# One TensorE-bound transformer block on one core: the operations of four engines in new orders

## The chip, the cores and the metric

The kernel runs on one NeuronCore of a Trainium2 chip. The metric is the device time of one execution in microseconds; the data lie in HBM before and after. Lower is better.

## What is computed

A block with adaptive layer norm, in float32, for x of shape (2, 1024, 128). Cut to what matters:

```python
mod = (silu(c) @ wmod).reshape(2, 6, 1, -1)          # shift, scale, gate, twice
h = layernorm(x) * (1 + ca) + sa
x = x + ga * attention(h)                            # 8 heads of 128, rope on q and k, causal softmax
h = layernorm(x) * (1 + cb) + sb
shared = (silu(h @ shared_gate) * (h @ shared_up)) @ shared_down
p = softmax(h @ router); keep the top 2 of 8 experts' weights as coef
routed = sum_e coef[:, e] * ((silu(h @ gate[e]) * (h @ up[e])) @ down[e])
x = x + gb * (routed + shared)
```

## The kernel before, in words

Every large product is made of three: each operand is split into a rounded high part and the low rest (both fp32r), and `product` (L1017 to L1022) adds high by high, high by low and low by high in PSUM. So each operand costs a cast on ACT (high) and a subtraction on DVE or POOL (low).

**Work and names.** There are two batches of eight heads, 16 heads n in all, and each of the five engines walks through its own written list of steps; semaphores alone order one engine against another. A step is a letter and its indices; the letters that count here:

- M, Z, r, Y (batch 0 and the last) or y (the others): statistics on DVE, mean and variance on DVE, the reciprocal root on POOL (L518), and the normalised rows on DVE (L817) or, for y, on POOL (L544), eight 128-row tiles. L i k: TensorE transposes half k of normalised rows i, ACT scales and casts (L624, L628), DVE takes the low part (L876). i = 0, 1 are the two batches ahead of attention, 2, 3 those ahead of the experts.
- Q n c: chunk c of head n's q and k (c = 0 and 2 are q, 1 and 3 are k; 512 columns each). DVE multiplies it by the sine and cosine tables (L833, L834), SP issues two DMAs that swap the halves (L472), a adds them (L523 on POOL, for head 0 L840 on DVE), h casts the high part (ACT, L636), l makes the low part (L528 on POOL, for head 0 L844 on DVE). There are two slots for these, four for head 0.
- P n t, S n t, X n t, I n t, N n t: for row tile t of head n, ACT puts the causal mask into PSUM (L659), TensorE adds the scores, DVE takes the negative row maximum (L850), ACT exponentiates with the row sum (L644), DVE inverts the sum (L855), POOL scales the row (L534). S n t is (t + 1) * 128 columns wide. Two pairs of banks hold the scores, so P n t waits for X n (t - 2).
- T n t u: TensorE transposes up to four blocks of the probabilities (L1034), ACT casts them (L671), DVE takes the low part (L869). V p u: the values of head pair p (ACT L664, DVE L860).
- A n k j: values by probabilities into the output bank; O n k: ACT scales and takes it (L684), POOL adds it to the sum over heads (L554). F b k: TensorE transposes that sum, DVE adds it to the rows (L881).
- E b, J b 0 to 4: router logits and the choice of two experts (DVE, one exponent on ACT). s i: POOL spreads coefficients (L562). U i, C i, H i, D i, q j, B j: for expert pair and half of the tokens i (20 groups; five of them make one half batch j), gate and up products, SiLU on ACT (L695), the gated product (DVE, L940), the coefficients' transpose and product (C, DVE L947; not for i = 0, 5, 10, 15), the split (H: ACT L702, DVE L952), the down product, its scaling on ACT (L706), and the transpose and addition to the rows (B). SP stores after B.
- W 0: the first head's q and k weights are split (ACT L598 and L600, DVE L770). W 2: those of the seven others (ACT, then POOL L510). W 1: the products of value and output weights on TensorE (L1027), W 3: their split (ACT L605, DVE L777). K 0, K 5, K 6: modulation products on TensorE (K 5, L1010) and what DVE makes of them. b: four matmuls that mark two banks (L1106). K 1: a first exponent that loads ACT's table (L609). K 2: SP loads the expert weights, after the last Q and V 7 3. K 3, K 4: their split on ACT and DVE.

**What sets the order.** `STAGE` (L40) is one text for each engine; `written` (L168) yields it for stage n from -2 to 17, where a name without a mark belongs to head n and a mark shifts the head by one. `START`, `PUT` and `LAST` (L74 to L106) hold the steps that don't repeat, and `expert_text` (L114) those of the experts. Q, V, T, L, F, E, C and B are ring units: TensorE fills them into three PSUM banks in turn, and fills one only when DVE has done the third before it. `order` (L178) gives DVE all ring units, and ACT those of V, T and L, in the order in which TensorE fills them, wherever the text has one:

```python
    kinds = {"DVE": RING_STEPS, "ACT": SPLIT_STEPS}.get(engine, "")
    filled = (step for step in written("PE") if step[0] in kinds)
    return [next(filled) if step[0] in kinds else step for step in written(engine)]
```

SP walks through DVE's list and does only its part of Q, K 2 and B: the swaps of a Q are issued behind those of the Qs before it. Each engine is in order: a step that waits holds all behind it.

Of the kernel before, what the change touches and what calls it, by code (L numbers as in the profile page):

```python
# [103 lines left out]
LAST = """
T' 4 1; I' 6; N' 6; I' 7; E 0; T' 5 0; N' 7; J 0 0; J 0 1; A' 0 0; T' 5 1; T' 6 0; T' 6 1; A' 0 1; T' 7 0; A' 0 2; A' 0 3
T' 7 1; O' 0; J 0 2; U 0; J 0 3; A' 1 0; A' 1 1; A' 1 2; A' 1 3; A' 1 4; A' 1 5; A' 1 6; A' 1 7; J 0 4  # L106
s 1; s 2; s 3; s 4; O' 1; F 1 0; U 1; H 0; F 1 1; M 3 0; M 3 1; C 1; Z 3; r 3
"""
BETWEEN = {3: "Y 3 0; Y 3 1", 4: "L 3 0; L 3 1", 5: "J 1 0; E 1; J 1 1; J 1 2", 9: "J 1 3; J 1 4"}
# [4 lines left out]
def expert_text():  # L114
    out = []
    for i in range(GROUPS + 3):
        if i < GROUPS:
            out.append(f"U {i}")
            if i % PAIRS:
                out.append(f"C {i}")  # L120
                if i + PAIRS < GROUPS:
                    out.append(f"s {i + PAIRS}")
        if 0 <= i - 1 < GROUPS:
            out.append(f"H {i - 1}")
        if 0 <= i - 2 < GROUPS:
            out.append(f"D {i - 2}")
            if (i - 2) % PAIRS == PAIRS - 1:
                out.append(f"q {(i - 2) // PAIRS}")
        if i >= 3 and (i - 3) % PAIRS == PAIRS - 1:
            out.append(f"B {(i - 3) // PAIRS}")  # L130
        if i in BETWEEN:
            out.append(BETWEEN[i])
    begun = LAST.replace("\n", ";").replace("; ", ";").split(";")
    return "; ".join(step for step in out if step not in begun)


def steps(text, n):
    for step in text.replace("\n", ";").split(";"):
        if not step.strip():
            continue  # L140
        name, *rest = step.split()
        rest = tuple(map(int, rest))
        if name == "v":
# [1080 lines left out]
```

## Time and profile before

| | us |
|---|---|
| median of 3 runs | 459.06 |
| lowest, highest | 458.96, 459.35 |
| the profiled execution | 458.81 |
| its span, from the first to the last instruction | 457.0 |
| PE busy (matmuls) | 421.3 (92%), x2484 |
| DVE busy | 377.5 (83%), x820 |
| ACT busy | 354.8 (78%), x781 |
| POOL busy | 317.7 (70%), x331 |

PE is TensorE, DVE VectorE, ACT ScalarE, POOL GpSimd, SP SyncE. The profiled execution took 1.8 us more than its span. Busy shares are averages over stages with different limits; a wait is put down to the semaphore that came last. Matmuls overlap in the rows: the next one starts before the end that is shown.

### The profile page before, as it was taken

The numbers are of one execution on the slowest core, as the hardware profiler recorded it, in microseconds if no ns is written. First come the engines' busy times: TensorE is split into PE (matmuls) and PEld (weight loads), VectorE is DVE, ScalarE is ACT, GpSimd is POOL, SyncE is SP. The second block draws the span as 40 slices with busy tenths as digits, with TensorE's granted clock in tenths as the row PEclk, the third lists the DMA queues.
The fourth block names the chain that finished last, engine by engine and source line by source line (L and its number), as shares of the span: only waits on it lengthen the run. The fifth ranks groups of instructions, "written<-read, shape, count | busy, mean of one in ns | idle before, by whom it ended". The sixth has DMA issues, their size and how long they took to land.

```text
span 457.0 us, 7557 instructions
## 1 busy us (share of the span) xinstructions
PE 421.3 (92%) x2484; PEld 363.4 (80%) x2484; DVE 377.5 (83%) x820; ACT 354.8 (78%) x781; POOL 317.7 (70%) x331
## 2 busy tenths in 40 slices
...
DMA packets 16390, 24.02 MB, mean 53 GB/s; under 512 B 2528, under 2 KB 7136, under 8 KB 16352
## 3 DMA queue, kind: packets, MB, share of 16 engines
...
q14 instruction: 18, 0.15, 0.1%
...
## 4 chain that ended last, share of the span: by engine, by line
PE 68%; DVE 10%; POOL 8%; ACT 8%; DMA 3%; issue 2%; SPq 0%; DVEq 0%; ACTq 0%
PE ps L1020 54%; PE ps L1034 13%; POOL turned L523 2%; ACT probsT_hi L671 2%; POOL probs L534 2%; ACT probs L644 2%; DMA swapped<-sin_part 1%; DMA ident<-in_ident_in 1%; POOL q_lo L528 1%; POOL attnT L554 1%; DVE turned L840 1%; ACT ps L659 1%; PE ps L1106 1%; ACT hT L624 1%; DVE probs L940 1%
## 5 line engine op out<-in xcount | busy, mean ns | idle before, releaser
L534 POOL TENSOR_SCALAR probs<-probs,inv_sum 128x128 f32<-128x128 f32 (+7 forms) x128 | 95.7, 751 | 48.5 <-DVE inv_sum L855 48.5
L869 DVE TENSOR_TENSOR probsT_lo<-ps,probsT_hi 128x512 fp32r<-128x512 f32 (+1 forms) x192 | 103.2, 551 | 18.1 <-ACT probsT_hi L671 17.9
L644 ACT ACTIVATE probs<-ps,neg_max 128x128 f32<-128x128 f32 (+7 forms) x128 | 95.5, 746 | 23.4 <-DVE neg_max L850 22.1
L850 DVE TENSOR_REDUCE neg_max<-ps 128x1 f32<-128x128 f32 (+7 forms) x128 | 95.6, 747 | 15.1 <-PE ps L1020 14.8
L1034 PE MATMUL ps<-ident,probs 128*128 128x128 f32 x592 | 95.0, 274 | 5.3 <-DVE probsT_lo L869 1.8
L671 ACT CAST probsT_hi<-ps 128x512 fp32r<-128x512 f32 (+1 forms) x192 | 89.8, 477 | 11.7 <-PE ps L1034 11.7
L1034 PEld LDWEIGHTS ps<-ident,probs 128*128 128x128 f32 x592 | 72.0, 140 | 19.2 <-DVE probsT_lo L869 3.6
L1020 PE MATMUL ps<-k_hi,q_hi 128*128 128x128 f32 (+2 forms) x192 | 76.2, 397 | 11.0 <-ACT ps L659 6.3
L523 POOL TENSOR_TENSOR turned<-turned,swapped 128x512 f32<-128x512 f32 x60 | 77.3, 1289 | 10.1 <-DMA swapped<-sin_part 10.1
L1020 PE MATMUL ps<-k_hi,q_lo 128*128 128x128 f32 (+2 forms) x192 | 67.1, 350 | 0.0
L1020 PE MATMUL ps<-k_lo,q_hi 128*128 128x128 f32 (+2 forms) x192 | 66.9, 349 | 0.0
L659 ACT COPY ps<-mask 128x256 f32<-128x256 f32 (+3 forms) x128 | 56.7, 444 | 4.3 <-DVE wvo_lo L777 0.4
L1020 PE MATMUL ps<-probsT_hi,v_head_hi 128*128 128x512 f32 (+3 forms) x128 | 50.3, 393 | 0.6 <-ACT headT L684 0.6
L1020 PEld LDWEIGHTS ps<-k_hi,q_hi 128*128 128x128 f32 x192 | 37.4, 195 | 16.7 <-ACT ps L659 9.0
L1020 PE MATMUL ps<-probsT_lo,v_head_hi 128*128 128x512 f32 (+3 forms) x128 | 45.9, 358 | 0.0
L1020 PE MATMUL ps<-probsT_hi,v_head_lo 128*128 128x512 f32 (+3 forms) x128 | 45.8, 358 | 0.0
L833 DVE TENSOR_TENSOR sin_part<-ps,tables 128x512 f32<-128x512 f32 x62 | 42.0, 678 | 3.7 <-POOL q_lo L528 3.5
L528 POOL TENSOR_TENSOR q_lo<-turned,q_hi 128x512 fp32r<-128x512 f32 x30 | 38.9, 1296 | 5.1 <-ACT q_hi L636 5.0
L834 DVE TENSOR_TENSOR turned<-ps,tables 128x512 f32<-128x512 f32 x62 | 42.1, 679 | 0.0
L528 POOL TENSOR_TENSOR k_lo<-turned,k_hi 128x512 fp32r<-128x512 f32 x30 | 38.7, 1289 | 3.2 <-ACT k_hi L636 3.1
L1020 PEld LDWEIGHTS ps<-k_hi,q_lo 128*128 128x128 f32 x192 | 37.2, 194 | 3.6
L1020 PEld LDWEIGHTS ps<-k_lo,q_hi 128*128 128x128 f32 x192 | 37.7, 196 | 2.8
...
## 6 DMA issues: line engine op xcount, KB each, us to landing
swapped<-sin_part SPq DMA_DIRECT2D x124, 128.0 KB, 2.3
...
```

The source lines that it names most:

```text
L523: pool.tensor_tensor(turned_at[slot], turned_at[slot], swapped_at[slot], ALU.add).then_inc(rotated_ready, 1)
L528: pool.tensor_tensor(qk_part(n, c, 1), turned_at[slot], qk_part(n, c, 0).bitcast(F32), ALU.subtract).then_inc(qk_ready, 1)
L534: pool.tensor_scalar(probs[:, t % 4, 0:w], probs[:, t % 4, 0:w], inv_sum[:, t:t + 1], 1.0, ALU.mult, ALU.mult).then_inc(probs_ready, 1)
L644: act.activation(probs[:, t % 4, 0:w], score_pair(t)[:, at:at + w], ACT.Exp, bias=neg_max[:, t:t + 1], accum_out=row_sum[:, t:t + 1]).then ...
L659: act.copy(score_pair(t)[:, dst:dst + w], mask[:, BLOCK - w:BLOCK]).then_inc(masked, 1)
L671: act.copy(probsT[t // TPB][0][:, j0:j0 + k, P * (t % TPB):P * (t % TPB + 1)], bank_of(unit)[:, 0:k * P].rearrange("p (j i) -> p j i", i=P ...
L833: dve.tensor_tensor(sin_at[slot], bank_of(unit), sin_sb[:, cols], ALU.mult)
L834: dve.tensor_tensor(turned_at[slot], bank_of(unit), cos_sb[:, cols], ALU.mult).then_inc(ring_done, 1)
L850: dve.tensor_reduce(neg_max[:, t:t + 1], score_pair(t)[:, at:at + (t + 1) * P], AX.X, ALU.max, negate=True).then_inc(max_ready, 1)
L869: dve.tensor_tensor(lo, bank_of(unit)[:, 0:k * P].rearrange("p (j i) -> p j i", i=P), hi.bitcast(F32), ALU.subtract).then_inc(ring_done, 1)
L1020: ins = pe.matmul(dst, lcols(left[a]), rcols(right[c]), start=first and k == 0, stop=last and k == 2, skip_group_check=onto)
L1034: ins = pe.transpose(bank[:, P * j:P * (j + 1)], tile, ident[:])
```

## The change

`STAGE` stays as it is and still gives stages 3 to 5 and 10 to 12. `START`, the short `LAST`, `expert_text` and the shorthand's special cases go; in their place three dictionaries hold a full list of steps for each engine: `FIRST` (all up to stage 3), `CHANGE` (stages 6 to 9) and `LAST` (from stage 13 to the end). The set of steps of every engine is the same as before, 685 on TensorE that issue work, 656 on DVE, 635 on ACT and 314 on POOL. `order` is unchanged. Some waits are made explicit or renamed to hold in the new orders. The diff, cut:

```diff
-HEAD_STEPS = "SXINTAOQahlP"
...
-START = """
-M 0 0; Z 0 0; r 0 0; M 0 1; Z 0 1; r 0 1; K 0; b; W 0; Y 0 0; Y 0 1; L 0 0; L 0 1; Q+ 0; Q+ 1; K 1; P+ 0; P+ 1; Q+ 2; W 2; a+ 0; a+ 1
-h+ 0; l+ 0; h+ 1; l+ 1; Q+ 3; W 1; K 5
-"""
 PUT = {
-    (0, 1, "PE"): "S 1; S 2; S 3; T 0 0; Q+ 0; T 1 0; S 4; Q+ 1; v 0; v 1",
-    (0, 1, "DVE"): "a 2; I 0; S 1; I 1; a 3; l 2; S 2; I 2; l 3; S 3; W 3; T 0 0; I 3; Q+ 0; T 1 0; S 4; I 4; Q+ 1; v 0; v 1",
...
+FIRST = {
+    "PE": """
+b; K 5; L 0 0; L 0 1; Q 0 0; Q 0 1; Q 0 2; W 1; Q 0 3; Q 1 0; Q 1 1; S 0 0; S 0 1; S 0 2; T 0 0 0; S 0 3; V 0 0; Q 1 2
+S 0 4; T 0 1 0; V 0 1; S 0 5; T 0 2 0; T 0 3 0; S 0 6; Q 1 3; T 0 4 0; S 0 7; T 0 4 1; V 0 2; T 0 5 0; S 1 0; T 0 5 1
...
+    "DVE": """
+M 0 0; M 0 1; Z 0 0; Z 0 1; K 0; Y 0 0; W 0; Y 0 1; L 0 0; L 0 1; Q 0 0; Q 0 1; Q 0 2; Q 0 3; a 0 0; a 0 1; a 0 2
+l 0 0; l 0 1; Q 1 0; S 0 0; S 0 1; W 3; I 0 0; a 0 3; S 0 2; Q 1 1; l 0 2; I 0 1; I 0 2; l 0 3; S 0 3; T 0 0 0; V 0 0
+S 0 4; I 0 3; Q 1 2; T 0 1 0; S 0 5; K 6; I 0 4; V 0 1; S 0 6; T 0 2 0; T 0 3 0; I 0 5; Q 1 3; T 0 4 0; T 0 4 1; I 0 6
+S 0 7; V 0 2; S 1 0; T 0 5 0; T 0 5 1; I 0 7; Q 2 0; I 1 0; T 0 6 0; S 1 1; T 0 6 1; T 0 7 0; S 1 2; Q 2 1; I 1 1
...
+    "ACT": """
+W 0; P 0 0; L 0 0; L 0 1; W 2; h 0 0; h 0 1; P 0 1; W 3; X 0 0; P 0 2; K 1; X 0 1; h 0 2; P 0 3; h 0 3; X 0 2; h 1 0
+P 0 4; T 0 0 0; V 0 0; X 0 3; P 0 5; T 0 1 0; V 0 1; X 0 4; P 0 6; h 1 1; T 0 2 0; T 0 3 0; X 0 5; P 0 7; X 0 6
...
+    "POOL": """
+r 0 0; r 0 1; W 2; N 0 0; a 1 0; N 0 1; l 1 0; N 0 2; N 0 3; a 1 1; N 0 4; l 1 1; a 1 2; N 0 5; l 1 2; N 0 6; a 1 3
...
+CHANGE = {
+    "PE": """
+T 5 5 0; S 6 0; V 3 0; V 3 1; T 5 5 1; S 6 1; A 5 0 0; T 5 6 0; Q 7 1; T 5 6 1; A 5 0 1; T 5 7 0; S 6 2; A 5 0 2
+A 5 0 3; Q 7 2; T 5 7 1; S 6 3; L 1 0; A 5 1 0; A 5 1 1; A 5 1 2; T 6 0 0; A 5 1 3; S 6 4; T 6 1 0; S 6 5; A 5 1 4
...
+LAST = {
+    "PE": """
...
+V 7 3; S 15 2; T 14 7 1; A 14 1 0; T 15 0 0; A 14 1 1; L 2 0; S 15 3; T 15 1 0; S 15 4; T 15 2 0; A 14 1 2; A 14 1 3
+A 14 1 4; S 15 5; S 15 6; T 15 3 0; A 14 1 5; A 14 1 6; A 14 1 7; T 15 4 0; L 2 1; S 15 7; A 15 0 0; T 15 4 1; E 0
+T 15 5 0; T 15 5 1; A 15 0 1; A 15 0 2; A 15 0 3; T 15 6 0; T 15 6 1; T 15 7 0; U 0; T 15 7 1; F 1 0; A 15 1 0
+A 15 1 1; A 15 1 2; A 15 1 3; A 15 1 4; A 15 1 5; A 15 1 6; A 15 1 7; U 1; U 2; F 1 1; D 0; C 1; U 3; C 2; C 3; U 4
+D 1; U 5; L 3 0; C 4; D 2; L 3 1; U 6; E 1; C 6; D 3; U 7; C 7; C 8; D 4; U 8; D 5; U 9; C 9; D 6; U 10; D 7; U 11
...
+D 14; U 18; B 2; D 15; C 18; U 19; C 19; D 16; D 17; D 18; D 19; B 3
...
+    "DVE": """
...
+S 15 6; K 4; I 15 5; T 15 3 0; T 15 4 0; S 15 7; I 15 6; L 2 1; T 15 4 1; E 0; I 15 7; T 15 5 0; T 15 5 1; J 0 1
+T 15 6 0; T 15 6 1; T 15 7 0; J 0 2; T 15 7 1; J 0 3; J 0 4; F 1 0; U 0; M 3 0; U 1; H 0; U 2; F 1 1; M 3 1; Z 3; C 1
...
+    "POOL": """
...
+l 15 0; a 15 1; y 2 1; y 2 2; O 13 0; l 15 1; N 14 4; a 15 2; N 14 5; N 14 6; a 15 3; N 14 7; l 15 2; N 15 0; y 2 3
+O 13 1; N 15 1; l 15 3; N 15 2; y 2 4; O 14 0; y 2 5; N 15 3; y 2 6; y 2 7; N 15 4; N 15 5; O 14 1; N 15 6; N 15 7
...
 def written(engine):
-    yield from steps(START, -1)
...
+    yield from steps(FIRST[engine])
+    for n in range(3, 6):
+        yield from stage(engine, n)
+    yield from steps(CHANGE[engine])
+    for n in range(10, 13):
+        yield from stage(engine, n)
+    yield from steps(LAST[engine])
...
                 if (n, t) == (0, 2):
-                    act.wait_ge(wqk_ready, 2)
+                    act.wait_ge(wqk_ready, 1)
...
+                if i == 0:
+                    act.wait_ge(outT_filled, NBLK * B * H)
                 act.copy(act_hl(i)[0], act_buf(i)).then_inc(act_hi_ready, 1)
...
-                                  ALU.subtract).then_inc(wqk_ready, 1)
+                                  ALU.subtract).then_inc(first_wqk_ready, 1)
...
                 if j == 0 and NBLK * n + k > 0:
                     pe.wait_ge(outT_taken, NBLK * n + k)
+                elif j == 0:
+                    pe.wait_ge(mod_steps, 3)
...
                     pe.wait_ge(mod_loaded, 16)
+                    pe.wait_ge(mod_steps, 1)
```

## Rows read from the trace of the kernel before

**Rows 1.** Windows by stretch: us, then busy and (instructions) of PE, PEld, DVE, ACT, POOL; clock; DMA.

```profile
13.70:57.13 43.43, 31.13 (x134) 25.37 (x135) 33.12 (x61) 24.39 (x50) 16.20 (x14) 0.76 0.28 66
57.13:97.09 39.96, 39.96 (x247) 35.41 (x245) 36.12 (x80) 35.80 (x83) 32.33 (x33) 1.00 0.22 50
97.09:160.77 63.68, 63.68 (x398) 56.74 (x398) 55.69 (x122) 57.32 (x133) 61.65 (x63) 1.00 0.22 50
160.77:248.16 87.39, 86.51 (x539) 76.16 (x538) 74.61 (x156) 78.80 (x181) 74.66 (x73) 1.00 0.21 49
...
312.65:357.08 44.43, 43.47 (x277) 38.76 (x275) 37.08 (x84) 39.09 (x92) 42.51 (x44) 1.00 0.21 48
357.08:386.73 29.65, 25.39 (x167) 21.42 (x166) 21.13 (x47) 24.14 (x52) 16.41 (x18) 1.00 0.10 35
386.73:410.34 23.61, 20.25 (x107) 16.10 (x106) 20.88 (x55) 11.60 (x19) 9.08 (x11) 1.00 0.00 1
...
430.48:443.16 12.68, 12.68 (x67) 10.40 (x66) 9.78 (x16) 6.21 (x12) 1.86 (x3) 1.00 0.08 23
```

**Rows 2.** Timeline of the start: start us, us, engine, line, operation, [idle before <-releaser].

```profile
14.28 1.28 ACT L609 ACT_TABLE_LOAD   x1
...
18.92 3.96 POOL L510 TENSOR_TENSOR wqk_lo<-probs,wqk_hi 128x1792 fp32r<-128x1792 f32 x1 [9.67 <-ACT wqk_hi L600]
19.24 4.79 DVE L840 TENSOR_TENSOR turned<-turned,swapped 128x512 f32<-128x512 f32 x2 [0.56 <-DMA swapped<-sin_part]
...
19.94 0.95 PE L1010 MATMUL ps<-csilu,attnT 128*128 128x2 f32 x8
...
25.55 0.45 PE L1020 MATMUL ps<-k_hi,q_hi 128*128 128x128 f32 x1 [4.66 <-DVE k_lo L844]
```

**Rows 3.** Windows of two stretches inside the start, columns as in rows 1.

```profile
26.00:28.00 2.00, 1.31 (x6) 1.02 (x6) 1.81 (x6) 1.10 (x4) 0.37 (x1) 0.50 0.12 29
...
32.00:34.00 2.00, 0.15 (x2) 0.00 (x0) 1.55 (x3) 1.56 (x4) 0.58 (x1) 1.00 0.00 0
```

**Rows 4.** Timeline from 35 to 43 us.

```profile
35.32 0.68 ACT L659 COPY ps<-mask 128x256 f32<-128x256 f32 x2 [0.42 <-DVE wvo_lo L777]
...
35.75 0.69 PE L1020 MATMUL ps<-k_hi,q_hi 128*128 128x384 f32 x1 [3.60 <-ACT ps L659]
...
42.15 1.29 POOL L523 TENSOR_TENSOR turned<-turned,swapped 128x512 f32<-128x512 f32 x1 [4.77 <-DMA swapped<-sin_part]
```

**Rows 5.** The page's groups (busy, mean ns | idle before) and its DMA issues (us to landing).

```profile
L534 POOL TENSOR_SCALAR probs<-probs,inv_sum 128x128 f32<-128x128 f32 (+7 forms) x128 | 95.7, 751 | 48.5 <-DVE inv_sum L855 48.5
...
L523 POOL TENSOR_TENSOR turned<-turned,swapped 128x512 f32<-128x512 f32 x60 | 77.3, 1289 | 10.1 <-DMA swapped<-sin_part 10.1
...
L833 DVE TENSOR_TENSOR sin_part<-ps,tables 128x512 f32<-128x512 f32 x62 | 42.0, 678 | 3.7 <-POOL q_lo L528 3.5
...
swapped<-sin_part SPq DMA_DIRECT2D x124, 128.0 KB, 2.3
```

**Rows 6.** Timeline of POOL and PE around stage 14.

```profile
342.44 0.80 POOL L544 TENSOR_SCALAR normed<-rows,mean,rstd 128x128 f32<-128x128 f32 x1
...
343.64 1.31 POOL L554 TENSOR_TENSOR attnT<-attnT,headT 128x512 f32<-128x512 f32 x1
...
346.95 1.26 POOL L534 TENSOR_SCALAR probs<-probs,inv_sum 128x384 f32<-128x384 f32 x2
...
347.69 0.52 PE L1034 MATMUL ps<-ident,probs 128*128 128x128 f32 x3 [0.96 <-POOL probs L534]
```

**Rows 7.** Timeline of PE: two waits of the last 80 us.

```profile
376.57 0.50 PE L1020 MATMUL ps<-k_hi,q_hi 128*128 128x512 f32 x1 [1.10 <-ACT ps L659]
...
396.79 0.63 PE L1034 MATMUL ps<-ident,attnT 128*128 128x128 f32 x4 [1.81 <-POOL attnT L554]
```

**Rows 8.** Timeline of the last group and the last row addition.

```profile
446.68 0.39 PE L1020 MATMUL ps<-q_hi,wqk_hi 128*128 128x512 f32 x1
...
453.62 0.69 DVE L881 TENSOR_TENSOR rows<-ps,rows 128x512 f32<-128x512 f32 x1 [2.56 <-PE ps L1034]
```

More of the change, by code:

```diff
@@ L104 @@
[L104 to L109, printed above, removed]
+    (3, 1): "Z 1",
+    (3, 4): "r 1",
+    (4, 0): "y 1 0",
+    (4, 2): "y 1 1",
@@ new lines @@
+T 7 5 0; T 7 5 1; Q 9 0; T 7 6 0; I 8 0; S 8 1; T 7 6 1; S 8 2; I 8 1; T 7 7 0; T 7 7 1; Q 9 1; S 8 3; S 8 4; I 8 2
+I 8 3; Q 9 2; T 8 0 0; I 8 4; S 8 5; T 8 1 0; S 8 6; T 8 2 0; Q 9 3; I 8 5; I 8 6; S 8 7; T 8 3 0; T 8 4 0; Q 10 0
+T 8 4 1; S 9 0; I 8 7; T 8 5 0; T 8 5 1; S 9 1; T 8 6 0; T 8 6 1; I 9 0; V 4 2; I 9 1; Q 10 1; S 9 2; T 8 7 0; S 9 3
+T 8 7 1; I 9 2; V 4 3; S 9 4; I 9 3; T 9 0 0; T 9 1 0; S 9 5; Q 10 2; I 9 4; S 9 6; T 9 2 0; Q 10 3; S 9 7; I 9 5
+T 9 3 0; T 9 4 0; Q 11 0
+""",
+    "ACT": """
@@ new lines @@
+H 13; U 14; B 0; C 14; U 15; H 14; H 15; U 16; B 1; C 16; U 17; C 17; H 16; B 2; U 18; H 17; C 18; U 19; C 19; H 18
+H 19; B 3
+""",
+    "ACT": """
+T 12 4 1; O 11 1; T 12 5 0; T 12 5 1; X 13 0; V 6 2; X 13 1; P 13 2; T 12 6 0; h 13 3; T 12 6 1; P 13 3; V 6 3
+T 12 7 0; X 13 2; O 12 0; V 7 0; P 13 4; h 14 0; T 12 7 1; X 13 3; P 13 5; T 13 0 0; T 13 1 0; X 13 4; P 13 6; X 13 5
+P 13 7; T 13 2 0; h 14 1; T 13 3 0; X 13 6; X 13 7; V 7 1; T 13 4 0; P 14 0; P 14 1; h 14 2; T 13 4 1; T 13 5 0
+O 12 1; X 14 0; T 13 5 1; P 14 2; X 14 1; T 13 6 0; h 14 3; T 13 6 1; P 14 3; T 13 7 0; X 14 2; P 14 4; T 13 7 1
@@ L110 @@
+O 13 1; N 15 1; l 15 3; N 15 2; y 2 4; O 14 0; y 2 5; N 15 3; y 2 6; y 2 7; N 15 4; N 15 5; O 14 1; N 15 6; N 15 7
+O 15 0; s 1; O 15 1; s 2; s 3; s 4; s 6; s 7; s 8; r 3; s 9; s 11; s 12; s 13; s 14; s 16; s 17; s 18; s 19
+""",
+}
 RING_STEPS = "QVTLFECB"
 SPLIT_STEPS = "VTL"
[L114 to L134, printed above, removed]
@@ L137, in steps @@
-def steps(text, n):
-    for step in text.replace("\n", ";").split(";"):
[L139 to L143, printed above, removed]
-            pair, unit = divmod(2 * n + rest[0], 4)
-            if 0 <= pair < B * H // 2:
-                yield ("V", pair, unit)
-        elif name[0] not in HEAD_STEPS:
-            yield (name[0],) + rest
-        else:
-            head = n + name.count("+") - name.count("'")
-            if 0 <= head < B * H:
-                yield (name[0], head) + rest
@@ L156, in put, with steps @@
-def put(n, line, engine):
-    return PUT.get((n, line, engine), PUT.get((n, line), ""))
-@functools.cache
-def placed(engine):
-    out = set(steps(START, -1)) | set(steps(LAST, B * H))
-    for stage, line, *_ in PUT:
-        out.update(steps(put(stage, line, engine), stage))
-    return out
-def written(engine):
-    yield from steps(START, -1)
-    for n in range(-2, B * H + 2):
-        for i, line in enumerate(STAGE[engine].strip().split("\n") + [""]):
-            yield from steps(put(n, i, engine), n)
-            yield from (step for step in steps(line, n) if step not in placed(engine))
-    yield from steps(LAST, B * H)
-    yield from steps(expert_text(), None)
+def steps(text):
+    for step in text.replace("\n", ";").split(";"):
+        if step.strip():
+            name, *rest = step.split()
+            yield (name,) + tuple(map(int, rest))
@@ new lines, in stage @@
+def stage(engine, n):
+    for i, line in enumerate(STAGE[engine].strip().split("\n") + [""]):
+        yield from steps(PUT.get((n, i), ""))
+        for name, *rest in steps(line):
+            if name == "v":
+                yield ("V",) + divmod(2 * n + rest[0], 4)
+            else:
+                yield (name[0], n + name.count("+") - name.count("'"), *rest)
+def written(engine):
+    yield from steps(FIRST[engine])
[5 more added lines that the diff above has]
+    yield from steps(LAST[engine])
```

116 lines of the change are left out of this document (100 added, 16 removed), and 7 rows, old and new, of the table PUT.

## The prediction, made before the changed kernel ran

> **What bounds the kernel now.** I read the windows by stretch first, with the edges laid on the first score tile of stages 3, 6, 10, 13 and 15, on the first gate product (386.73) and on the second batch's router (410.34). In stages 3 to 5 TensorE is busy for all of 63.68 us [rows 1]: 398 matmuls, one every 0.160 us, 21.23 us a stage. There nothing but TensorE's own work counts, and an order cannot help. So the question is where TensorE is not fed. By that pitch the 134 + 247 matmuls from 13.70 to 97.09 need 61.0 us and take 83.4: 22.4 us are lost, nearly all before 57.13. Stages 6 to 9 take 87.39 us, where four stages and two transposed row units (0.35 each) need 85.6: 1.8 lost. Stages 13 and 14 take 44.43 for 42.5: 2.0 lost. From 357.08 the loss is denser: in 386.73 to 410.34 the 107 matmuls need 20.3 us at the pitch of the full expert stretch (67 in 12.68) and take 23.6, with DVE busy for 20.9 of them [rows 1]. So the change has some 32 us to work on, and the rest of the 457.0 is closed to it.
>
> Then the timeline, where these losses lie. Head 0's first scores wait 4.66 us for the low part of k; that chain stood behind one DVE addition, which with its neighbour took 4.79 us where two take 1.3, and it ended as POOL's weight split (18.92, 3.96 us) did [rows 2]. TensorE then runs for a while at half clock (0.50, which is 1.2 GHz, at 26 to 28) after its idle time, and at 32 to 34 it has the full 2.4 GHz and nothing to do [rows 3]. The fifth score tile waits 3.60 us for a mask copy, which waited for W 3 on DVE; head 1's first rotation sum on POOL starts only at 42.15 [rows 4]. Near the end POOL has no idle time, and row normalisations y and an output sum O stand ahead of N 14 2, for which TensorE waits [rows 6]; then S 15 7 waits 1.10 us for its mask, and F 1 1 1.81 us for POOL's O 15 1 [rows 7].
>
> **The start, part by part.** (1) K 5 now comes ahead of L 0 0 and costs its 0.95 us [rows 2] on the chain: before it lay in the wait that follows. Z 0 0 also waits for the second load of rows, but under K 5. The queries' first product starts at 14.65 instead of 13.70. (2) ACT splits the other heads' weights at once: K 1 with its table load (1.28) [rows 2] goes behind X 0 0, where the load falls into ACT's wait for the first maximum. If the load were bound to that wait it would cost 1.3 once. POOL's split then starts about 17.7 and ends about 21.7, not 22.88. (3) DVE takes Q 0 3 ahead of the first addition. W 1 is ahead of Q 0 3 on TensorE, so this ends about 22; three additions and two low parts of 0.65 each then run clear of the split and end at 25.1. SP issues the swaps in DVE's order, and the first three land in 2.3 us from their issue [rows 5], before 22. S 0 0 starts about 25.2, against 25.55: the 0.95 is won back. (4) Q 1 0 and Q 1 1 run on TensorE in that wait; before they came after S 0 3 and S 0 4. Their products on DVE are 1.3 each (two of 678 ns) [rows 5], done by 26.3 and 30.7. So POOL starts head 1's first sum about 29 instead of 42.15. What these push back is S 0 0's maximum, by one Q, 0.8 us on that chain. (5) W 3 stands before the first reciprocal: that one is 1 us later, but the mask of S 0 4 is there at 31.7, and l 0 3 at 32.2 sets S 0 4: 32.3 instead of 35.75. (6) From there DVE has no pause when the steps are laid one after the other by hand at their durations and handovers of about 0.1 us: S 0 4, Q 1 2, S 0 5, K 6, V 0 1, S 0 6, Q 1 3, S 0 7 end at 45.1. TensorE needs about 23.2 us of work before S 1 0, in either order nearly the same, and afterwards is fed at the stage pitch, about 1 to 2 us behind DVE. The lost time of the start falls from 22.4 to about 12.8: 9.6 us won, if every handover goes as placed. POOL then holds 15.8 us of N, a and l for 29 to 49 and is no bound.
>
> Here the Trainium skill speaks against the change. Rows first: the DVE addition with both inputs in SBUF stood still until POOL's tensor_tensor ended, 3.5 us [rows 2]. SBUF — State Buffer, "Who interferes with whom", says that such a DVE instruction and a GpSimd one that reads SBUF exclude each other, the first to start holding the port. The trace agrees. By the rule alone, the first start that is too late costs the whole other instruction.
>
> The new order frees a 0 0 from the split (in the sum above), but pulls POOL's sums of head 1 into the time of a 0 3, l 0 2 and l 0 3, each of which can then stand for one POOL step of 1.29 [rows 5]: up to 3.9 us less won, nothing if they fall between. I take 1.6 with the other handovers, **start: 8.0 won, between 3.5 and 10**.
>
> **Stages 6 to 9.** L 1 0 and L 1 1 go behind the third score tile's neighbours, V and Q units are spread, and POOL takes O and l in another order. All loss gone is 1.8, but a stage that nothing is wrong with also holds a few short waits. **1.3 won**, between -1 (a new wait of the size in rows 7) and 1.8.
>
> **From stage 13 on.** (a) POOL's work up to l 15 2 is the same but for four of the eight y (0.8 each) [rows 6], now put later, 3.2 us, between the last N, where POOL was idle (16.41 busy of 29.65) [rows 1]. N 14 7 then ends about 357.6, in time; T 14 7 no longer waits. Needed for it: L 2 1 moves from just after L 2 0 to before S 15 7, so y 2 7 (by 369) is in time for it. (b) V 7 3 moves behind S 15 1, and with it SP's load of the expert weights, on SP behind the last swap; it lands about 367.6 and K 3 follows on ACT at 368.5, ahead of X 15 5. K 4 on DVE is then ahead of I 15 5 and holds N 15 5 by 2.2 us, under E 0 and the sums A. S 15 7 starts about 372.5 instead of 376.57 [rows 7], U 0 at 379.2 instead of 386.73. (c) F 1 0 moves ahead of A 15 1, U 1 and U 2 ahead of F 1 1, so the two additions have cover: POOL's O 15 0 is 1.29 and O 15 1 starts only when the last A is taken. The routing J on DVE then goes through without a pause from 379 to 387; T 15 7 1 stands behind J 0 2 there, which A 15 1 4 awaits, 0 to 1 us. (d) From U 1 to E 1 DVE is full in this layout as it nearly was before (20.9 of 23.6), so this stretch shrinks by 2 us only: E 1 at 400.8 instead of 410.34. (e) From E 1 on the work and its few waits stay; D 16 moves behind C 19, so U 19 comes one down product (0.7) earlier and the chain from its start to the end, 446.68 to 457.02 [rows 8], stays 10.3. Sum 9.5 + 0.8 = 10.3, if all goes as placed. H 0's new wait for the last A, A 0 0 0's wait for K 6 and the renamed semaphore cost nothing: all are met long before. I take **9.1 won**, between 4 (little more than POOL's 3.2 us comes through, DVE gives the rest back) and 10.8.
>
> **Sum.** 8.0 + 1.3 + 9.1 = 18.4 off the profiled execution's own 458.81 (span 457.0): 440.4. The three runs shown have a median of 459.06, 0.25 more, so 440.7.
>
> **Rivals.** First, the handovers slip (chance 0.30): DVE's port waits at the start (3.9) and a DVE that is the bound from stage 15 on, its routing included. For it: DVE's 20.9 of 23.6. Against: POOL does little there, 9.1. Gains 4.5, 0.5 and 5: 449; the case spans 443.8 to 452. Second, the order is as good as placed and half clock vanishes as well (0.14): the start's clock was 0.76 on average over 43 us [rows 1], and a TensorE that is fed sooner may keep 2.4 GHz from 41 on. Then 9.6 to 11, 1.8, 10.8 are won: 435.5 to 437.5. Third, slower (0.03): the place is the rewritten stages 0 to 2, 6 to 9 and 13 to 15, where POOL's new order puts an a, l or O of 1.29 ahead of an N that TensorE's next transpose waits for, as in rows 6. Two such steps a stage that are not hidden are 2.6 us, in ten stages 26, on top of 440.7: 466.7. It decides from 1.8 us lost per rewritten stage. Against it: POOL has 74.66 busy of 87.39 in stages 6 to 9 [rows 1], so it can catch up there, and its lists hold N close behind its I. Fourth, the lists say the same as the old text (0.01), since order() still sorts the ring units by TensorE; but S, A, N and l differ openly. 459.
>
> **Numbers.** Forecast 440.7 with 0.52 (437.5 to 443.8), slipped 0.30, better still 0.14, slower 0.03, same 0.01. The range takes the forecast, the greater part of slipped and of better: 436 to 448.5. A measurement of this kernel can tell about 0.2% (0.9 us) from nothing; by that, faster 0.96, same 0.01, slower 0.03.
>
> **What would show it.** After: POOL's first sum near 29 to 30 and S 0 4 near 32; TensorE without idle time from about 45 instead of 57; stage 3's first score near 89; the first DVE addition 0.7 us, not 4.2; no wait on POOL's N above 0.5 in stage 14; U 0 near 370, E 1 near 392. The sum is wrong if stage 3 starts after 92, if stages 6 to 9 take more than 88, or if the time from S 13 0 to the end is not 10 us shorter than 144.4 within 3.

## The result, and the profile after

The changed kernel takes **438.04 us**, median of 4 runs (436.46 to 438.86); the kernel before, on the same chip, 459.01 (458.54 to 459.35). The ratio is 0.954, 95% interval 0.951 to 0.9569: 21.0 us faster. The forecast was 440.7, the range 436 to 448.5. The profiled execution took 438.41, its span is 436.6. On another chip the same order took 438.83 against 458.15, 19.3 us less (below).

The windows of the changed kernel, columns as in [rows 1]. The edges are its own first score tiles of stages 3, 6, 10, 13 and 15, then U 0, E 1 and U 19:

```profile
13.34:41.10 27.76, 22.21 (x96) 17.81 (x97) 23.48 (x49) 19.39 (x39) 13.10 (x11) 0.76 0.37 91
41.10:87.37 46.27, 44.79 (x277) 39.80 (x276) 42.10 (x93) 40.18 (x94) 36.52 (x36) 1.00 0.23 52
87.37:151.95 64.58, 64.25 (x402) 57.22 (x402) 55.55 (x120) 57.59 (x136) 62.07 (x62) 1.00 0.22 50
151.95:237.98 86.03, 86.03 (x536) 76.13 (x534) 74.57 (x154) 77.43 (x181) 74.15 (x73) 1.00 0.22 50
302.45:346.46 44.01, 44.01 (x280) 39.45 (x279) 37.58 (x85) 38.25 (x91) 40.79 (x41) 1.00 0.21 49
346.46:370.10 23.64, 23.46 (x160) 20.64 (x159) 18.96 (x42) 22.43 (x52) 19.41 (x21) 1.00 0.12 43
370.10:392.51 22.41, 21.48 (x114) 17.14 (x113) 20.27 (x56) 11.76 (x20) 9.75 (x11) 1.00 0.00 1
392.51:426.19 33.68, 33.68 (x184) 28.11 (x184) 30.02 (x60) 20.05 (x34) 5.65 (x8) 1.00 0.05 16
```

TensorE is busy in 44.79 of the 46.27 us that follow 41.10; before, it first became so at 57. It loses nothing in stages 6 to 9 and 13 to 14, and nearly nothing from there to U 0. Two edges need care. T 5 5 0 now comes ahead of S 6 0, so 0.65 us of work is counted one window earlier: stages 3 to 9 together take 150.61 instead of 151.07. And T 15 7 1 now comes behind U 0, U 6 ahead of E 1 and D 3 behind it, so the windows around U 0 and E 1 hold slightly different work too (seven matmuls more between the two than before).

The times of the key steps, in the two profiled executions:

| start of | before | after | won since the line above |
|---|---|---|---|
| S 0 0 | 25.55 | 25.54 | 0.0 |
| S 0 4 | 35.75 | 33.34 | 2.4 |
| S 0 7 | 49.41 | 41.10 | 5.9 |
| S 3 0 | 97.09 | 87.37 | 1.4 |
| S 10 0 | 248.16 | 237.98 | 0.5 |
| S 13 0 | 312.65 | 302.45 | 0.0 |
| U 0 | 386.73 | 370.10 | 6.4 |
| E 1 | 410.34 | 392.51 | 1.2 |
| U 19 | 446.68 | 426.19 | 2.7 |
| end | 457.02 | 436.62 | -0.1 |

So 9.7 us come from the start, 0.5 from stages 3 to 9, 10.2 from stage 13 on. The first figure holds for this profile alone: in the six profiles whose start has exactly this order, S 3 0 begins between 86.17 and 89.07, which is 8.0 to 10.9 us ahead of 97.09.

The start of the changed kernel, from its timeline, columns as in [rows 2]. L591 is POOL's split, L604 and L924 the additions a, L609 and L928 the low parts l, L615 the row scaling N, L1111 is W 1:

```profile
17.16 4.03 POOL L591 TENSOR_TENSOR wqk_lo<-probs,wqk_hi 128x1792 fp32r<-128x1792 f32 x1 [8.29 <-ACT wqk_hi L681]
17.34 3.01 PE L1111 MATMUL ps<-probs 128*128 128x128 f32 x16
22.30 1.28 DVE L924 TENSOR_TENSOR turned<-turned,swapped 128x512 f32<-128x512 f32 x2
25.54 0.30 PE L1104 MATMUL ps<-k_hi,q_hi 128*128 128x128 f32 x1 [2.56 <-DVE k_lo L928]
28.30 0.67 DVE L924 TENSOR_TENSOR hT<-hT,normed 128x512 f32<-128x512 f32 x1
28.49 0.73 POOL L615 TENSOR_SCALAR probs<-probs,inv_sum 128x128 f32<-128x128 f32 x1 [7.30 <-DVE inv_sum L939]
29.84 1.28 POOL L604 TENSOR_TENSOR turned<-turned,swapped 128x512 f32<-128x512 f32 x1 [0.62 <-DMA swapped<-sin_part]
```

Against [rows 2] and [rows 4]: the two first additions take 1.28 us instead of 4.79, and head 1's first sum on POOL starts at 29.84 instead of 42.15. The wait ahead of the first score is 2.56, not 4.66, because two Qs of head 1 fill it; the score itself comes no earlier. The port did bite, on both sides. POOL's N 0 0 overlaps DVE's a 0 3, which started first, and took 0.73 us (0.72 to 0.74 in every profile with the new start, 0.37 in those with the old one); N 1 0, of the same shape, takes 0.39 in the same trace. And DVE's l 0 2, which starts under POOL's first sum of head 1, took 0.79 us here and 1.01 to 1.12 in the other five profiles of this start; l 0 3 behind it takes 0.67.

POOL around N 14 2 in stage 14, which answers to [rows 6]:

```profile
332.74 1.31 POOL L635 TENSOR_TENSOR attnT<-attnT,headT 128x512 f32<-128x512 f32 x1
334.02 1.26 POOL L615 TENSOR_SCALAR probs<-probs,inv_sum 128x384 f32<-128x384 f32 x2
336.56 0.49 PE L1118 MATMUL ps<-ident,probs 128*128 128x128 f32 x3
338.13 1.57 POOL L625 TENSOR_SCALAR normed<-rows,mean,rstd 128x128 f32<-128x128 f32 x2
```

O 12 1 still stands ahead of N 14 2, but no y does: y 2 1 and y 2 2 come at 338.13. N 14 2 starts 31.6 us after S 13 0 instead of 34.3, well ahead of its transpose at 336.56, and TensorE goes through stage 14 without a wait. The second addition of the head sum, which answers to F 1 1 in [rows 7]:

```profile
378.06 1.29 POOL L635 TENSOR_TENSOR attnT<-attnT,headT 128x512 f32<-128x512 f32 x1 [1.54 <-ACT headT L765]
379.94 0.60 PE L1118 MATMUL ps<-ident,attnT 128*128 128x128 f32 x4
```

The addition still takes 1.29 us, but U 1 and U 2 lie beside it, and F 1 1 has no idle time in brackets.

### The profile page after: what moved, and what is told of

It reads as the page before. It is cut to its first block, busy times and chain, and to the rows that moved or that the text cites. A ratio compares the mean times of both kernels' runs of the same rounds, so it can differ in the third digit from the quotient of the medians.

```text
span 436.6 us, 7561 instructions
## 1 busy us (share of the span) xinstructions
PE 416.4 (95%) x2484; PEld 361.9 (83%) x2484; DVE 371.5 (85%) x820; ACT 351.5 (81%) x781; POOL 320.9 (74%) x331
## 4 chain that ended last, share of the span: by engine, by line
PE 87%; DVE 7%; DMA 2%; issue 1%; ACT 1%; POOL 1%; SPq 0%; DVEq 0%
PE ps L1104 68%; PE ps L1118 17%; DMA ident<-in_ident_in 1%; DVE neg_max L934 1%; DMA swapped<-sin_part 1%; PE ps L1192 1%; PE ps L1162 1%; DVE probsT_lo L1036 1%; PE ps L1111 1%; DVE probs L1024 1%; DVE normed L901 1%; DVE sin_part L917 1%; DVE turned L918 1%; DVE probs L1031 0%; DVE probsT_lo L953 0%
## 5 line engine op out<-in xcount | busy, mean ns | idle before, releaser
L615 POOL TENSOR_SCALAR probs<-probs,inv_sum 128x128 f32<-128x128 f32 (+7 forms) x128 | 97.0, 762 | 31.3 <-DVE inv_sum L939 31.2
L934 DVE TENSOR_REDUCE neg_max<-ps 128x1 f32<-128x128 f32 (+7 forms) x128 | 95.9, 750 | 19.7 <-PE ps L1104 19.6
L725 ACT ACTIVATE probs<-ps,neg_max 128x128 f32<-128x128 f32 (+7 forms) x128 | 95.9, 749 | 10.2 <-DVE neg_max L934 9.3
L1118 PE MATMUL ps<-ident,probs 128*128 128x128 f32 x592 | 93.7, 274 | 3.2 <-POOL probs L615 1.7
L604 POOL TENSOR_TENSOR turned<-turned,swapped 128x512 f32<-128x512 f32 x60 | 77.7, 1295 | 12.9 <-DMA swapped<-sin_part 12.7
L1118 PEld LDWEIGHTS ps<-ident,probs 128*128 128x128 f32 x592 | 71.1, 141 | 15.1 <-issue 3.7
L1104 PE MATMUL ps<-k_hi,q_hi 128*128 128x128 f32 (+2 forms) x192 | 73.5, 383 | 4.0 <-DVE k_lo L928 2.6
L1104 PE MATMUL ps<-k_hi,q_lo 128*128 128x128 f32 (+2 forms) x192 | 66.2, 345 | 0.0
L1104 PE MATMUL ps<-k_lo,q_hi 128*128 128x128 f32 (+2 forms) x192 | 65.9, 343 | 0.0
L1104 PE MATMUL ps<-probsT_hi,v_head_hi 128*128 128x512 f32 (+3 forms) x128 | 49.8, 389 | 0.2 <-DVE probsT_lo L953 0.2
L1104 PE MATMUL ps<-probsT_hi,v_head_lo 128*128 128x512 f32 (+3 forms) x128 | 45.9, 358 | 0.0
L1104 PE MATMUL ps<-probsT_lo,v_head_hi 128*128 128x512 f32 (+3 forms) x128 | 45.7, 357 | 0.0
L1104 PEld LDWEIGHTS ps<-k_hi,q_hi 128*128 128x128 f32 x192 | 36.7, 191 | 8.1 <-ACT ps L740 4.7
L609 POOL TENSOR_TENSOR q_lo<-turned,q_hi 128x512 fp32r<-128x512 f32 x30 | 38.9, 1297 | 5.0 <-ACT q_hi L717 4.9
L609 POOL TENSOR_TENSOR k_lo<-turned,k_hi 128x512 fp32r<-128x512 f32 x30 | 38.9, 1298 | 2.1 <-ACT k_hi L717 2.1
L1104 PEld LDWEIGHTS ps<-k_lo,q_hi 128*128 128x128 f32 x192 | 36.7, 191 | 3.1
L1104 PEld LDWEIGHTS ps<-k_hi,q_lo 128*128 128x128 f32 x192 | 36.4, 190 | 3.5
```

The source lines that it names most:

```text
L604: pool.tensor_tensor(turned_at[slot], turned_at[slot], swapped_at[slot], ALU.add).then_inc(rotated_ready, 1)
L609: pool.tensor_tensor(qk_part(n, c, 1), turned_at[slot], qk_part(n, c, 0).bitcast(F32), ALU.subtract).then_inc(qk_ready, 1)
L615: pool.tensor_scalar(probs[:, t % 4, 0:w], probs[:, t % 4, 0:w], inv_sum[:, t:t + 1], 1.0, ALU.mult, ALU.mult).then_inc(probs_ready, 1)
L725: act.activation(probs[:, t % 4, 0:w], score_pair(t)[:, at:at + w], ACT.Exp, bias=neg_max[:, t:t + 1], accum_out=row_sum[:, t:t + 1]).then ...
L934: dve.tensor_reduce(neg_max[:, t:t + 1], score_pair(t)[:, at:at + (t + 1) * P], AX.X, ALU.max, negate=True).then_inc(max_ready, 1)
L1104: ins = pe.matmul(dst, lcols(left[a]), rcols(right[c]), start=first and k == 0, stop=last and k == 2, skip_group_check=onto)
```

## The experiments

Each kernel is the changed one with some steps in another place; every step is still done. In the kernels of the experiments the lists are longer, so their lines are 32 higher than those of the changed kernel (L1104 is L1136 there). Each time has a median, its runs' bounds and the ratio to the kernel before on the same chip. One profiled execution differs from the next by up to 3 us up to S 3 0 (above) and by 0.1 us from S 13 0 to the end (134.11 to 134.23 in the eight profiles with the whole new end). So in the tail the stretches from step to step decide; at the start a single profile settles only what is larger than that spread.

**The three lists alone.** In each, two of the three parts have the old order.

```diff
-    yield from steps(FIRST[engine])
+    ...
-    yield from steps(LAST[engine])
+    ...
```

First only: 

> Only the start has the new order, all from stage 3 on the old one. Theory of parts (each part removes its own unfed stretches of TensorE, and the wins add): 9.5 us less than the kernel before, 449.5, and stage 3 starts near 87.4. Rival (the wins hang together: what the start wins is taken up by the old order of the later stages, as stages 3 to 5 gave back 0.9): 451 to 453.

Measured: 448.69 us (447.87 to 450.27), ratio 0.9794 (0.9767 to 0.9822). Stage 3 starts at 86.17; from S 13 0 to the end it takes 144.4 us, as before.

Change only: 

> Only stages 6 to 9 have the new order. Theory of parts: 1.4 us less, 457.6, stages 6 to 9 in 86.0 us instead of 87.4. Rival (the 1.36 us in the changed kernel's trace came from its different state on entry, not from the order): 458.5 to 459.5.

Measured: 457.30 us (455.91 to 458.31), ratio 0.9979 (0.996 to 0.9997). S 3 0 to S 10 0 takes 150.07 instead of 151.07.

Last only: 

> Only the part from stage 13 on has the new order. Theory of parts: 10.2 us less, 448.8. Rival (the new last part needs the engines as the new start leaves them, above all a POOL that is ahead): 451 to 454.

Measured: 448.78 us (448.04 to 448.88), ratio 0.9789 (0.9772 to 0.9806). S 13 0 to the end takes 134.11 instead of 144.37.

The parts add up: the product of the three ratios is 0.957, and 0.954 was measured for all three. The three were measured on one chip, all together on another; on the chip of the later runs it was 0.9587. Nothing that one part wins is seen to be lost in another, and the unchanged stages between carry the gain through: in the changed kernel TensorE is idle for 0.33 us in stages 3 to 5 and for nothing in 10 to 12 (64.47 of 64.47).

**The changed kernel again,** on the chip of three of the later runs. 

> The changed kernel's order once more, its three lists written as one, to stand beside the next three on the same chip. 436.5 to 439; from S 0 0 to stage 3 61 to 63 us, from S 13 0 to the end 134.2.

Measured: 438.83 us (437.63 to 442.76), ratio 0.9587 (0.9554 to 0.9621). S 0 0 to S 3 0 took 59.9 us, against 61.8 in the first profile and the 61 to 63 expected; the six profiles of this start have 59.9 to 63.1. S 13 0 to the end took 134.20, as expected.

**Head 1's early products back to their old place.**

```diff
 PE:
-Q 0 3; Q 1 0; Q 1 1; S 0 0; S 0 1; S 0 2; T 0 0 0; S 0 3; V 0 0; Q 1 2; S 0 4; T 0 1 0; V 0 1
+Q 0 3; S 0 0; S 0 1; S 0 2; T 0 0 0; S 0 3; Q 1 0; V 0 0; S 0 4; Q 1 1; T 0 1 0; Q 1 2; V 0 1
 POOL:
-W 2; N 0 0; a 1 0; N 0 1; l 1 0; N 0 2; N 0 3; a 1 1
+W 2; N 0 0; N 0 1; N 0 2; a 1 0; N 0 3; l 1 0; a 1 1
...
```

> The changed kernel with Q 1 0, Q 1 1 and Q 1 2, and a 1 0, l 1 0 and h 1 0 behind them, put back to about their old places; W 3, K 1, W 2 and Q 0 3 stay as changed. Theory (the early chunks of head 1 carry most of the start's 9.7 us, since POOL gets its first sum 12 us earlier): 5 to 8 us more than the changed kernel, 443 to 446. Rival (the mask for S 0 4 and the earlier weight split carry it): at most 1.5 us more, under 439.6.

Measured: 443.74 us (443.34 to 444.18), ratio 0.9683 (0.9666 to 0.9699). S 0 0 to S 3 0 takes 67.25 us instead of 61.83, so this move carries some 5.4 us, more than half of what the start won; both profiles have the late landing of the last section. Up to S 1 4, ahead of that landing, it is 32.64 instead of 27.49 or, in the second profile, 26.95: 5.2 to 5.7. The first score starts no earlier for it (26.16): the products were truly in the shadow of that wait.

**W 3 back behind the fourth score tile,** on DVE alone.

```diff
-S 0 0; S 0 1; W 3; I 0 0; ... l 0 3; S 0 3; T 0 0 0
+S 0 0; S 0 1; I 0 0; ... l 0 3; S 0 3; W 3; T 0 0 0
```

> The changed kernel with W 3 on DVE put back behind S 0 3. Theory (the mask of S 0 4 waits for W 3): S 0 4 comes 1.5 to 2.5 us later against S 0 0, and 1 to 2 us of that last to the end, 439 to 440. Rival (the early chunks alone carry the start): under 0.5 us.

Measured: 442.21 us (440.18 to 443.51), ratio 0.966 (0.9629 to 0.9691). S 0 0 to S 0 4 takes 11.49 us instead of 7.80 (7.1 to 7.9 in the six profiles of the new start), and S 0 0 to S 3 0 64.69 instead of 61.83: 2.9 us, more than either theory gave it. Even that is too little, because the changed kernel's first profile has the late landing of the last section behind S 1 4 and this one hasn't (S 1 4 to S 3 0: 34.34 and 32.90). S 0 0 to S 1 4 takes 31.78 us here, 27.49 and 26.95 in the two profiles of the changed kernel: 4.3 to 4.8 us. The medians on this chip, 442.21 and 438.83, are 3.4 apart. The timeline of this kernel shows two engines behind the one DVE step:

```profile
32.30 1.27 DVE L893 TENSOR_TENSOR wvo_lo<-ps,wvo_hi 128x512 fp32r<-128x512 f32 x2
33.60 0.38 ACT L772 COPY ps<-mask 128x256 f32<-128x256 f32 x1 [2.45 <-DVE wvo_lo L893]
33.71 0.55 PE L1136 MATMUL ps<-wvo_hi,hT_hi 128*128 128x256 f32 x1 [3.25 <-DVE wvo_lo L893]
```

Not only the mask copy of S 0 4 waits, as the prediction had it, but V 0 0 too, which is ahead of S 0 4 on TensorE in the new order.

**The port: two additions put under POOL's split again.**

```diff
-Q 0 1; Q 0 2; Q 0 3; a 0 0; a 0 1; a 0 2
+Q 0 1; Q 0 2; a 0 0; a 0 1; Q 0 3; a 0 2
```

> The changed kernel with a 0 0 and a 0 1 ahead of Q 0 3 on DVE, so that they become ready while POOL runs the weight split W 2. Port theory (a DVE instruction with two SBUF inputs stands still until the POOL one that holds the port ends): a 0 0 starts about 20 and ends 0.5 to 0.6 us after the split's end near 21.2, a duration over 1.2 us. Rival (the 4.19 us before were a late DMA or a merged record): 0.68 us. The whole within 1 us of the changed kernel.

Measured, in one run: 439.06 us. POOL's split and the two additions, from its timeline:

```profile
18.07 4.01 POOL L623 TENSOR_TENSOR wqk_lo<-probs,wqk_hi 128x1792 fp32r<-128x1792 f32 x1 [9.14 <-ACT wqk_hi L713]
20.94 2.28 DVE L956 TENSOR_TENSOR turned<-turned,swapped 128x512 f32<-128x512 f32 x2 [0.63 <-DMA swapped<-sin_part]
```

Two additions take 2.28 us, 1.00 more than in the changed kernel. The pair ends at 23.22 and the second is 0.68, so the first ended near 22.6, half a microsecond behind the end of the split at 22.08: it stood still until the split was done, then worked. This run doesn't stand alone. In eight traces the first addition starts while the split runs, 0.1 to 3.7 us ahead of its end (the kernel before, with 24.03 against 22.88, and this run among them), and in each the pair ends 1.14 to 1.16 us behind the split. So when DVE reaches the additions decides this, as in [rows 2]. The Trainium skill, SBUF — State Buffer, "Who interferes with whom", says that a DVE instruction with two SBUF inputs contends with a GpSimd one that reads SBUF, and that the order of issue decides which of them is blocked. The trace agrees. It costs little here, because when the swaps have landed (20.94) only 1.1 us of the split is left.

**K 5 behind the Qs of head 1,** on TensorE alone.

```diff
-b; K 5; L 0 0; ... Q 0 3; Q 1 0; Q 1 1; S 0 0
+b; L 0 0; ... Q 0 3; Q 1 0; Q 1 1; K 5; S 0 0
```

> The changed kernel with K 5 moved from ahead of L 0 0 to behind Q 1 1 on TensorE. Theory (K 5's 0.95 us lies on the chain to the first scores): the time from the mark b to S 0 0 is 0.9 us shorter than the changed kernel's 19.2, and the whole 0.5 to 1 us less. Rival (the chain to S 0 0 is set by POOL's weight split and its load, not by TensorE): b to Q 0 0 shorter, S 0 0 and the whole unchanged.

Measured: 438.35 us (435.65 to 441.27), ratio 0.9567 (0.9513 to 0.9621). The time can't tell it from the changed kernel; the profile has b to S 0 0 in 17.57 us instead of 19.16, but in the other runs of the new order that stretch lies between 17.9 and 19.6 anyway. Inconclusive: the 0.95 is neither shown nor refuted.

**The row normalisations y early again,** on POOL alone.

```diff
-N 13 7; N 14 0; l 14 3; N 14 1; a 15 0; O 12 1; N 14 2; N 14 3; l 15 0; a 15 1; y 2 1; y 2 2; O 13 0; l 15 1; N 14 4; a 15 2; N 14 5
+N 13 7; y 2 1; N 14 0; l 14 3; y 2 2; N 14 1; a 15 0; O 12 1; y 2 3; N 14 2; N 14 3; l 15 0; a 15 1; O 13 0; l 15 1; y 2 4; N 14 4; a 15 2; y 2 5; y 2 6; N 14 5
...
```

> The changed kernel with POOL's y 2 1 to y 2 7 put back to their old places among N 14; L 2 1 and all else stay. Theory (POOL is the bound of stage 14, and putting four y's behind it wins 3.2 us): T 14 7 0 comes 2.5 to 3.5 us later against S 13 0, and the whole is 2.5 to 3.5 us more, 440.5 to 441.5. Rival (the tail's win comes from TensorE's and DVE's new orders): under 1 us more.

Measured: 441.40 us (438.89 to 442.26), ratio 0.9624 (0.9588 to 0.966). S 13 0 to the end takes 135.35 us instead of 134.17: 1.2 us, less than the theory had. S 13 0 to T 14 7 0 takes 48.09 instead of 46.68, 1.4 us where 2.5 to 3.5 were expected, and then nothing more is lost. The whole time is 2.6 us above the changed kernel's median on this chip, with intervals that overlap.

**The same, and L 2 1 right behind L 2 0.**

```diff
 PE, and alike on DVE and ACT:
-A 14 1 1; L 2 0; S 15 3; T 15 1 0; ... A 14 1 7; T 15 4 0; L 2 1; S 15 7
+A 14 1 1; L 2 0; L 2 1; S 15 3; T 15 1 0; ... A 14 1 7; T 15 4 0; S 15 7
```

> The changed kernel with the y's early as in the run with the rows early, and L 2 1 directly behind L 2 0 on TensorE, ACT and DVE, as before the change. Theory after that run (the y's are worth 1.2 us, L 2 1's 1.4 us on ACT and its place ahead of X 15 3 the larger part of the 3.2 us won between S 15 0 and S 15 7): that stretch 2 to 3 us longer than 16.3, the whole from S 13 0 3 to 4.5 us longer than 134.2. Rival (L 2 1's place is worth nothing): as with the y's alone, 135.4.

Measured: 445.04 us (442.46 to 446.87), ratio 0.9705 (0.9675 to 0.9735), clear of the kernel with y alone. S 13 0 to the end takes 140.65 us, 5.3 more than with y alone, all of it between S 15 0 and U 0 (28.95 against 23.70). ACT's list from the timeline of this kernel, and what TensorE waits for:

```profile
355.52 0.80 ACT L737 ACTIVATE hT<-ps,mod_all 128x512 f32<-128x512 f32 x1
356.35 0.62 ACT L741 CAST hT_hi<-hT 128x512 fp32r<-128x512 f32 x1
356.88 0.78 ACT L737 ACTIVATE hT<-ps,mod_all 128x512 f32<-128x512 f32 x1
357.68 0.62 ACT L741 CAST hT_hi<-hT 128x512 fp32r<-128x512 f32 x1
357.72 0.44 PE L1150 MATMUL ps<-ident,probs 128*128 128x128 f32 x2 [0.98 <-DVE probsT_lo L985]
358.21 0.68 ACT L757 ACTIVATE probs<-ps,neg_max 128x512 f32<-128x512 f32 x1
360.55 0.55 PE L1150 MATMUL ps<-ident,probs 128*128 128x128 f32 x3 [1.51 <-DVE hT_lo L992]
```

Four ACT operations of two L units stand back to back from 355.52 to 358.30, and the exponent X 15 3 behind them. Two units L in a row also hold two of the three ring banks; what that adds was not told apart. In the changed kernel L 2 0 is transposed at 353.30 and L 2 1 at 362.36, nine microseconds apart. S 15 0 to S 15 7 takes 19.53 us instead of 16.30: 3.2 us, a little above the expected 2 to 3. The other 2.0 come between S 15 7 and U 0 (9.42 against 7.40), and there the two profiles differ in the clock:

```profile
367.27:376.69 9.42, 8.83 (x55) 8.07 (x54) 6.18 (x16) 5.59 (x12) 4.46 (x5) 0.82 0.01 2
```

The granted clock of this window, S 15 7 to U 0, is 0.82; with y alone it is 1.00, and TensorE is busy for 7.23 us there instead of 8.83. From 371.98 to 375.39 it is 0.50, 1.2 GHz; ahead of the window, from S 15 0, TensorE was busy for 16.54 of 19.53 us. Whether the idle time that this order makes brought that about is open; the kernel before, with L 2 1 in the same place, has 1.00 from 357.08 to 386.73. By the ratios the two kernels are 3.7 us apart. **The place of L 2 1 is the largest single item of the tail, 3.2 us by the queue behind it and up to 5.3 with what came after,** where the prediction counted it as nothing of its own.

**F 1 0 behind the last A, F 1 1 ahead of U 2,** on TensorE alone.

```diff
-U 0; T 15 7 1; F 1 0; A 15 1 0; ... A 15 1 7; U 1; U 2; F 1 1; D 0
+U 0; T 15 7 1; A 15 1 0; ... A 15 1 7; F 1 0; U 1; F 1 1; U 2; D 0
```

> The changed kernel with TensorE's F 1 0 put back behind the last A and F 1 1 ahead of U 2. Theory (F 1 1 behind U 2 hides POOL's 1.29 us for O 15 1): F 1 1 waits 1.3 to 1.9 us again, and 1 to 1.8 us of it last to the end. Rival (DVE is full there, so TensorE's wait only takes the place of a later one): under 0.4 us more from S 13 0 to the end.

Measured: 440.46 us (436.09 to 441.16), ratio 0.9585 (0.9542 to 0.9627). The last A to U 2 takes 3.08 us instead of 1.73, of which 0.4 is the idle time of this line; the rest are the two F, which now lie inside the stretch:

```profile
380.33 0.63 PE L1150 MATMUL ps<-ident,attnT 128*128 128x128 f32 x4 [0.39 <-POOL attnT L667]
```

S 13 0 to the end takes 134.90: 0.7 us, between the two expectations. With U 1 alone as cover most of the addition is hidden. The whole time, 0.9585 beside 0.9587 for the changed kernel on this chip, can't show it.

**A version of my own: K 5 behind Q 1 1, W 1 behind Q 0 3, and N 1 2 ahead of a 2 1.**

```diff
-b; K 5; L 0 0; L 0 1; Q 0 0; Q 0 1; Q 0 2; W 1; Q 0 3; Q 1 0; Q 1 1; S 0 0
+b; L 0 0; L 0 1; Q 0 0; Q 0 1; Q 0 2; Q 0 3; W 1; Q 1 0; Q 1 1; K 5; S 0 0
 POOL:
-l 2 0; a 2 1; N 1 2; N 1 3
+l 2 0; N 1 2; a 2 1; N 1 3
```

> The changed kernel with K 5 behind Q 1 1, W 1 behind Q 0 3, and POOL's N 1 2 ahead of a 2 1. Theory (K 5 and a W 1 at half clock lie on the chain to the first scores, and T 1 2 0 waits 1.48 us for N 1 2 behind a late swap): 1.5 to 3 us less than the changed kernel, 435 to 436.5. Rival (the weight split on POOL, which holds the port until 21.1, sets the chain, and the stall moves on to S 1 6): 0 to 1 us less.

Measured: 436.35 us (435.27 to 439.14), ratio 0.9529 (0.9504 to 0.9555), beside 0.9587 (0.9554 to 0.9621) for the changed kernel on the same chip: 2.5 us less, the lowest median of all, with intervals that just meet. Beside the changed kernel's first measurement, 0.954 (0.951 to 0.9569), nothing is won, so the gain is not certain. The start in its timeline:

```profile
17.36 3.99 POOL L623 TENSOR_TENSOR wqk_lo<-probs,wqk_hi 128x1792 fp32r<-128x1792 f32 x1 [6.81 <-ACT wqk_hi L713]
17.46 1.95 PE L1143 MATMUL ps<-probs 128*128 128x128 f32 x16
20.11 2.40 DVE L956 TENSOR_TENSOR turned<-turned,swapped 128x512 f32<-128x512 f32 x2
23.64 1.70 PE L1126 MATMUL ps<-csilu,attnT 128*128 128x2 f32 x8
```

The additions come so early (20.11) that POOL's split, until 21.35, holds them: 2.40 us. So the split reaches into the chain to the first score again. And K 5, here 1.70 us long at a granted clock of 0.50, is still running when the low part for which S 0 0 waits is there (24.31): S 0 0 starts 0.9 us later, at 25.21. K 5 behind S 0 0 was not tried. Which of the three moves brings the gain was not told apart; the wait ahead of T 1 2 0, for which N 1 2 was moved, is absent from the changed kernel's second profile too.

## Why the prediction was right, and what it mis-sized

**The start: 8.0 forecast, 9.7 measured,** and 8.0 to 10.9 over the six profiles. The order of events came out as laid down: first additions clear of the split, head 1's first sum near 29 to 30 (29.84), no lasting idle time from about 45. Step (4), the early Qs, is the core, with 5 to 6 us. Step (5) was right in kind and undersized: W 3 is worth 4.3 to 4.8 us up to S 1 4. It was costed through the mask copy alone, which hid that V 0 0 waits as well. S 0 4 came at 33.34, not 32.3. Step (1), K 5 for 0.95, is not confirmed, and steps (2) and (3), the earlier split and Q 0 3 ahead of the additions, were not tested alone. They did not bring the first score forward: S 0 0 starts at 25.54 where it was 25.55. By hand without the discount of 1.6 the start was 9.6, but with profiles that differ by 3 us the match with 9.7 is partly luck, and the times do not say whether the discount was needed. The traces show what the port took: 0.1 us from DVE in this profile and 0.3 to 0.4 in the five others (l 0 2), where up to 3.9 was reckoned with, and 0.35 from POOL (N 0 0), which the prediction did not ask for and which was early anyway.

**Stages 6 to 9: 1.3 forecast, 1.0 measured** (S 3 0 to S 10 0, change only), and 0.0021 of the time by the ratio. The 1.36 by which the window from S 6 0 shrinks would flatter it, since T 5 5 0 has left that window.

**From stage 13 on: 9.1 forecast, 10.2 measured.** The total by hand was 10.3, and the signs that the prediction named were met (U 0 near 370: 370.10; E 1 near 392: 392.51). But those two were met by luck: the stages ahead had won 10.2 us and not the 9.3 they were given. Counted from S 13 0 the layout had U 0 after 66.55 us, E 1 after 88.15 and the end after 134.07; measured are 67.65, 90.06 and 134.17. So 1.9 us that were laid for the stretch up to E 1 did not come, and as much came behind it, where the prediction had only the 0.8 of D 16: there TensorE is now busy for all of 33.68 us up to U 19, and D 18 waits 0.26 us instead of 0.97.

The account behind the total was wrong as well. Step (a) gave the y, 3.2 us of POOL, as the lead item; alone they are worth 1.2, because POOL had slack behind them. The move of L 2 1, in the same step "needed for it", was given no price, and is worth 3.2 to 5.3. It appeared in the sum only through the layout: the layout put S 15 7 and U 0 near the right place without saying why. So a right total stood on a wrong reason, and only the experiments on single moves showed it. Of step (c) 0.7 us is shown. What else is won behind U 0, of 3.8 in all, was not tested step by step.

**The rivals.** Slipped handovers did not come: DVE is busy for 20.27 of the 22.41 us between U 0 and E 1, fuller than before, and still TensorE has 21.48. "Better still" came true in its mechanism and not in its time. The granted clock from the first Q to S 0 7 is 0.76 after, the mean that [rows 1] has up to 57.13; since the stretch is shorter, that is some 13 us at the lower level, 1.2 GHz, instead of some 21. And behind it the half clock is gone, as the rival had it. TensorE was fed sooner: from 13 to 35 us it is busy for 17.25 us, before for 13.10. The window from 35 to 60 us, first of the kernel before, then of the changed one:

```profile
35.00:60.00 25.00, 20.90 (x100) 17.54 (x101) 17.95 (x41) 15.32 (x35) 13.68 (x14) 0.80 0.23 53
35.00:60.00 25.00, 22.38 (x136) 19.16 (x135) 22.67 (x56) 21.89 (x51) 19.22 (x19) 1.00 0.23 54
```

How much of the start's gain is the clock's and how much the feeding's was not separated: no run holds the one and changes the other. The rival's time, 435.5 to 437.5, was missed by 0.5 (its own terms, 22.2 to 23.6 us off 459.06, give 435.5 to 436.9). Slower was refuted by the windows: stages 6 to 9 and 13 to 14 have no idle time on TensorE, stage 15 up to U 0 has 0.2 us, where the rival needed 1.8 a stage.

**The sum.** 20.4 us by the profiled executions, 21.0 by the medians, 18.4 forecast. The start gave 1.7 more than forecast, the tail 1.1 more, stages 3 to 9 in this profile 0.8 less: 2.0. The other 0.6 is how the two profiled executions stand to their medians (0.20 below before, 0.37 above after).
